# Moving two layer normalisations of a cross-attention stage to ScalarE, with a shorter routing step placed earlier on VectorE

## What was changed

ScalarE applies both normalisations as `scale * x + offset` in place of VectorE. GpSimd makes the offset, minus mean times inverse root, in one more operation for each tile and normalisation. On VectorE the routing of tile p-1 now stands ahead of the second residual addition of tile p. It reads the logits in PSUM directly, compares with the integer indices directly, and keeps the counts of the two choices apart, so that three of its small operations (copy of logits, cast of indices, addition of the choices) are gone. TensorE adds up the two choices instead, with twice as many small matrix products for the counts.

```diff
@@ ScalarE
             for p in CROSS_STEPS:
                 if has(p + 3):
+                    q = p + 3
+                    act.wait_ge(s_r1, q + 1)
+                    nc.scalar.activation(x_rows[:, q, :], acc[:, q, :], ACT.Identity, bias=off1[:, q:q + 1],
+                                         scale=rs1[:, q:q + 1]).then_inc(s_x1, 1)
+                if has(p - 1):
+                    q = p - 1
+                    act.wait_ge(s_r2, q + 1)
+                    nc.scalar.activation(x2[:, q, :], z2[q % 2][:, :], ACT.Identity, bias=off2[:, q:q + 1],
+                                         scale=rs2[:, q:q + 1]).then_inc(s_x2, 1)
@@ GpSimd
+            def root_and_offset(q, mv, rs, off, eps_and_root, done):
+
+                inv_root(rs[:, q:q + 1], mv[:, q, 1:2], eps_and_root, eps_and_root, 2 * q + 1, eps_ln[:, :])
+                pool.wait_ge(eps_and_root, 2 * q + 2)
+                nc.gpsimd.tensor_scalar(off[:, q:q + 1], mv[:, q, 0:1], rs[:, q:q + 1], -1.0, ALU.mult, ALU.mult
+                                        ).then_inc(done, 1)
...
-                    inv_root(rs1[:, q:q + 1], mv1[:, q, 1:2], s_e1, s_r1, q + 1, eps_ln[:, :])
+                    root_and_offset(q, mv1, rs1, off1, s_e1, s_r1)
...
-                    inv_root(rs2[:, p:p + 1], mv2[:, p, 1:2], s_e2, s_r2, p + 1, eps_ln[:, :])
+                    root_and_offset(p, mv2, rs2, off2, s_e2, s_r2)
@@ VectorE
-                if has(p + 3):
-                    q = p + 3
-                    dve.wait_ge(s_r1, q + 1)
-                    nc.vector.tensor_scalar(x_rows[:, q, :], acc[:, q, :], mv1[:, q, 0:1], rs1[:, q:q + 1],
-                                            ALU.subtract, ALU.mult).then_inc(s_x1, 1)
...
-                if has(p - 1):
-                    q = p - 1
-                    dve.wait_ge(s_r2, q + 1)
-                    nc.vector.tensor_scalar(x2[:, q, :], z2[q % 2][:, :], mv2[:, q, 0:1], rs2[:, q:q + 1],
-                                            ALU.subtract, ALU.mult).then_inc(s_x2, 1)
...
+                if has(p - 1):
+
+                    q = p - 1
+                    dve.wait_ge(s_rt, q + 1)
+                    nc.vector.max(best[:, q, :], ps_x1[:, 0:E]).then_inc(s_sort, 1)
+                    dve.wait_ge(s_sort, q + 1)
+                    nc.vector.max_index(best_at[:, q, :], best[:, q, :], ps_x1[:, 0:E]).then_inc(s_at, 1)
+                    dve.wait_ge(s_at, q + 1)
+                    tt(pick[:, q, :, :], numbers[:, None, 0:E].to_broadcast([P, 2, E]),
+                       best_at[:, q, 0:2, None].to_broadcast([P, 2, E]), ALU.is_equal).then_inc(s_pk2, 1)
+                    dve.wait_ge(s_pk2, q + 1)
+                    tt(sofar[:, q + 1, :, :], sofar[:, q, :, :], pick[:, q, :, :], ALU.add).then_inc(s_both, 1)
                 if has(p):
                     dve.wait_ge(s_wcd, p + 1)
                     dve.wait_ge(s_x1b, p + 1)
+                    if p >= 2:
+                        dve.wait_ge(s_x2, p - 1)
                     tt(z2[p % 2][:, :], ps_x[:, 0:HID], acc[:, p, :], ALU.add).then_inc(s_z2, 1)
...
-                if has(p - 1):
-                    (the routing as it was: copy, max, max_index, cast, is_equal, add of both, add to sofar)
@@ TensorE
-                    pe.wait_ge(s_both, 2 * q + 2)
-                    pe.wait_ge(s_lg, q + 1)
+                    pe.wait_ge(s_both, q + 1)
+                    pe.wait_ge(s_at, q + 1)
                     if q == TT - 1:
 
                         pe.wait_ge(s_x2T, TT)
-                        mm(ps_s[:, 0:E], ones[:, :], sofar[:, TT, :], start=True, stop=True).then_inc(s_tot, 1)
-                    mm(ps_x1[:, E:2 * E], ones[:, :], sofar[:, q, :], start=True, stop=False)
-                    mm(ps_x1[:, E:2 * E], before[:, :], both[:, q, :], start=False, stop=True).then_inc(s_cnt, 1)
+                        for k in range(2):
+                            ins = mm(ps_s[:, 0:E], ones[:, :], sofar[:, TT, k, :], start=(k == 0), stop=(k == 1))
+                        ins.then_inc(s_tot, 1)
+                    for n, (of, rows) in enumerate(((ones, sofar), (before, pick))):
+                        for k in range(2):
+                            ins = mm(ps_x1[:, E:2 * E], of[:, :], rows[:, q, k, :], start=(n == 0 and k == 0),
+                                     stop=(n == 1 and k == 1))
+                    ins.then_inc(s_cnt, 1)
```

More of the change, by code:

```diff
@@ L67, in decoder_layer @@
         eps_ln = sb("eps_ln", [P, 1])
+        off1 = sb("off1", [P, TT])
+        off2 = sb("off2", [P, TT])
         x_rows = sb("x_rows", [P, TT, HID])
@@ L95, in decoder_layer @@
         base = sb("base", [P, E])
-        logit = sb("logit", [P, TT, E])
         best = sb("best", [P, TT, E])
@@ L100, in decoder_layer @@
         pick = sb("pick", [P, TT, 2, E])
-        both = sb("both", [P, TT, E])
-        sofar = sb("sofar", [P, TT + 1, E])
+        sofar = sb("sofar", [P, TT + 1, 2, E])
         pos = sb("pos", [P, TT, E])
@@ L226, in decoder_layer @@
         s_pms, s_ms, s_rms = sem("squares_summed"), sem("mean_square"), sem("rms_ready")
-        s_z1, s_b1, s_m1, s_e1, s_r1 = sem("z1"), sem("bn1"), sem("mv1"), sem("eps1"), sem("rstd1")
+        s_z1, s_b1, s_m1, s_e1, s_r1 = sem("z1"), sem("bn1"), sem("mv1"), sem("eps_and_root1"), sem("off1_ready")
         s_x1, s_x1b = sem("x1_ready"), sem("x1_plus_bias")
-        s_z2, s_b2, s_m2, s_e2, s_r2 = sem("z2"), sem("bn2"), sem("mv2"), sem("eps2"), sem("rstd2")
+        s_z2, s_b2, s_m2, s_e2, s_r2 = sem("z2"), sem("bn2"), sem("mv2"), sem("eps_and_root2"), sem("off2_ready")
         s_x2 = sem("x2_ready")
@@ L236, in decoder_layer @@
         s_xot, s_xoT, s_wcd = sem("xo_turned"), sem("xoT_ready"), sem("wc_done")
-        s_x2t, s_x2T, s_rt, s_lg = sem("x2_turned"), sem("x2T_ready"), sem("router_done"), sem("logits_ready")
+        s_x2t, s_x2T, s_rt = sem("x2_turned"), sem("x2T_ready"), sem("router_done")
         s_sort, s_at, s_ch, s_pk2 = sem("logits_sorted"), sem("places_found"), sem("choice_numbers"), sem("choice_made")
@@ L453, in _ @@
                 if has(p + 3):
+                    q = p + 3
[7 more added lines that the diff above has]
+                                         scale=rs2[:, q:q + 1]).then_inc(s_x2, 1)
+                if has(p + 3):
                     act.wait_ge(s_x1t, p + 4)
@@ L568, in _ @@
                            allow_small_or_imprecise_dtypes=True).then_inc(s_rc, 1)
-            nc.gpsimd.memset(sofar[:, 0, :], 0.0).then_inc(s_rc, 1)
+            nc.gpsimd.memset(sofar[:, 0, :, :], 0.0).then_inc(s_rc, 1)
             nc.gpsimd.memset(ident[:, :], 0.0).then_inc(s_cm, 1)
@@ L984, in _ @@
             tt(ratio[:, :], best[:, :, 1], best[:, :, 0], ALU.subtract).then_inc(s_dif, 1)
+            nc.vector.tensor_copy(chosen[:, :, :], best_at[:, :, 0:2]).then_inc(s_ch, 1)
+            dve.wait_ge(s_ch, 1)
             tt(lower[:, :], chosen[:, :, 0], chosen[:, :, 1], ALU.is_lt)
```

## The computation

```python
x = _layernorm(x + attention(x))                 # 16 heads of 128, causal with decay
x = _layernorm(x + cross_attention(x, ctx, ctx)) # 16 heads of 16, softmax over 64 keys, then @ Wc.T + bc
x = _layernorm(x + mixture(x))                   # 8 experts, top 2 of softmax(x @ Wg.T), inner width 704
...
def _layernorm(x, axis=-1, eps=1e-05):
    m = jnp.mean(x, axis=axis, keepdims=True)
    v = jnp.var(x, axis=axis, keepdims=True)
    return (x - m) / jnp.sqrt(v + eps)
```

## The kernel as it stood

| what | before |
|---|---|
| median time | 607.6 us |
| profiled execution: its own time | 607.48 us |
| its span | 605.7 us |
| cross stage in the trace, about | 318 to 408 us |
| starts of the eight output products (L1265) | 336.2, 342.95, 350.86, 358.81, 366.72, 374.34, 380.80, about 387.8 us |
| 343.4 to 350.8 us: busy PE / DVE / ACT / POOL | 6.66 / 6.56 / 2.77 / 2.22 us of 7.40 |
| 358.1 to 365.5 us: the same | 6.62 / 6.65 / 3.28 / 5.68 us of 7.40 |
| 387.8 to 400.0 us: the same; granted clock | 5.44 / 4.91 / 0.38 / 7.61 us of 12.20; 0.65 |
| GpSimd, second step of an inverse root (L599) | 0.56 us each |
| GpSimd, operations on two or four columns (L597, L615, L618) | 0.19 to 0.25 us each |
| last count matrix products: L1241, L1242, L1243 | 0.60, 0.43, 0.44 us |

### Its profile

One profiled execution on the slowest core, in us unless ns is written; L12 is line 12 of the kernel. 1 busy time (PEld: TensorE's weight loads), 2 busy tenths in 40 slices (PEclk: granted clock), 3 DMA queues, 4 the chain that ended last, 5 costly groups with the idle time before them and its releaser, 6 DMA issues.

```text
span 605.7 us, 10107 instructions
## 1 busy us (share of the span) xinstructions
PE 541.9 (89%) x3458; PEld 443.8 (73%) x3459; DVE 272.3 (45%) x581; ACT 180.6 (30%) x337; POOL 127.6 (21%) x179
## 2 busy tenths in 40 slices
PE   4699999999999999999986989678999999999940
PEld 3588989899898998989884667465677666767630
DVE  7626364543626345363537887451222122222236
ACT  2245343333443344343313443102122121212100
POOL 6412120210211121020133355640000000000164
PEclk9699999999999999999998999979999999999985
DMA  7102020020201002038999656620303313001133
GB/s 192 43 1 88 2 86 0 0 87 0 87 0 58 29 0 87 0 105 195 351 347 335 227 186 211 199 90 17 131 27 127 124 35 130 26 26 35 32 99 122
DMA packets 41496, 59.59 MB, mean 98 GB/s; under 512 B 9216, under 2 KB 33792, under 8 KB 40448
## 3 DMA queue, kind: packets, MB, share of 16 engines
q1 hardware_dynamic: 34032, 49.71, 25.7%
q10 hardware_dynamic: 5904, 5.38, 2.8%
q0 software_dynamic: 1536, 4.20, 2.2%
HBM read 36.72 MB, written 22.54 MB: 98 GB/s over the span
## 4 chain that ended last, share of the span: by engine, by line
PE 71%; DVE 12%; issue 9%; POOL 4%; DMA 2%; ACT 0%; DVEq 0%; POOLq 0%; ACTq 0%
PE ps_qkgv L1059 16%; PE ps_qkgv L1292 16%; PE ps_y L1311 9%; PE ps_qkgv L1071 8%; PE ps_y L1108 7%; PE ps_o L1093 4%; PE ps_s L1082 3%; DVE wo_s L779 2%; PE ps_s L1324 2%; PE ps_y L1265 1%; DVE slope L683 1%; POOL y_got L646 1%; DVE w_l L702 1%; PE ps_y L1170 1%; PE ps_y L1221 1%
## 5 line engine op out<-in xcount | busy, mean ns | idle before, releaser
L1292 PE MATMUL ps_qkgv<-w,xtT 128*128 x320 | 98.2, 460 | 1.3 <-issue 0.7
L587 POOL TENSOR_TENSOR sq_acc<-sq_acc,o_sq 128x512 f32<-128x512 f32 x32 | 47.2, 1474 | 243.7 <-ACT o_sq L420 237.3
L1292 PEld LDWEIGHTS ps_qkgv<-w,xtT 128*128 128x128 f32 x320 | 59.2, 190 | 31.4 <-issue 1.8
L1059 PE MATMUL ps_qkgv<-xh,w_l 128*128 128x512 f32 x192 | 65.9, 425 | 12.4 <-DVE w_l L702 12.4
L1007 DVE TENSOR_TENSOR hid<-act_h,ps_qkgv 128x352 f32<-128x352 f32 x40 | 20.9, 521 | 87.9 <-ACT act_h L515 87.9
L1059 PE MATMUL ps_qkgv<-xl,w_h 128*128 128x512 f32 x192 | 60.2, 395 | 0.0
L1311 PE MATMUL ps_y<-w,hidT 128*128 x240 | 59.1, 388 | 1.1 <-ACT hidT L530 1.1
L1059 PE MATMUL ps_qkgv<-xh,w_h 128*128 128x512 f32 x192 | 59.7, 392 | 0.0
L729 DVE TENSOR_TENSOR pT<-ps_s,decay 128x512 f32<-128x512 f32 x32 | 22.1, 690 | 71.9 <-PE ps_s L1082 71.9
L1311 PEld LDWEIGHTS ps_y<-w,hidT 128*128 128x128 f32 x240 | 42.4, 189 | 12.4 <-issue 8.0
L1059 PEld LDWEIGHTS ps_qkgv<-xl,w_h 128*128 128x128 f32 x192 | 36.4, 190 | 8.3
(11 more groups left out here) (203 smaller groups left out, 939.0 us busy)
## 6 DMA issues: line engine op xcount, KB each, us to landing
w<-in_w SPq DMA_DIRECT2D x8, 1408.0 KB, 6.3
x_sorted<-zero SPq DMA_DIRECT2D x1, 8192.0 KB, 26.1
y_sorted<-zero SPq DMA_DIRECT2D x1, 8192.0 KB, 50.9
w_raw<-in_wa SPq DMA_DIRECT2D x16, 384.0 KB, 3.5
w<-in_w2a SPq DMA_DIRECT2D x8, 640.0 KB, 3.9
xt_rows<-x_sorted ACTq DMA_DIRECT2D x21, 128.0 KB, 2.0
y_sorted<-y_rows ACTq DMA_DIRECT2D x20, 128.0 KB, 1.7
wv_raw<-in_wv SPq DMA_DIRECT2D x8, 256.0 KB, 2.9
```

The costliest lines, as they stand in the source:

```text
L587: nc.gpsimd.tensor_tensor(half, half, o_sq[s % 2][:, :], ALU.add).then_inc(s_sqa, 1)
L1059: ins = mm(bank[:, :], w[:, k, which, :], x[:, k, toks], start=(i == 0), stop=(i == len(passes) - 1))
L1292: ins = mm(sc_all[:, 2 * c + g, 0:HB], xtT[par][:, k, :], w13[:, bass.ds(at, 1), k, col:col + HB].rearrange("p a n -> p (a n)"), start=(k ...
```

## Measured

Run time went up by 1.1%.

The changed kernel takes 614.29 us (median of five executions, 613.71 to 617.88) against 607.6 us before: a ratio of 1.0108 with a 95% interval from 1.0073 to 1.0143, about 6.6 us slower.

The account below looks back on a forecast made before the run. It took TensorE as almost the limit in the cross stage's full steps and GpSimd as the chain at the end. Terms -1.6 + 0.6 - 0.3 + 0.5 + 0.5 + 0.65 + 1.4 - 0.6, about +1.2 us, gave 608.8 us, range 605.2 to 610.6.

Parts of the forecast that it names:

- -1.6 at the start: Cross stage start: VectorE no longer waits 1.34 us for the inverse root before each first normalisation; with smaller gains, -1.6 us.
- three times -0.35: Full steps: ScalarE, free at 362.02, has the tile ready near 362.45, so TensorE goes on about 0.35 us earlier.
- -0.8 at the sixth output product: Sixth output product: its wait of about 0.8 us for the second normalisation on VectorE should go.
- +0.5 for two offsets: End of the cross stage: GpSimd is the chain, and two offsets there give +0.5 us.
- 0.5 in each of five steps: TensorE's full order: doubled count products add about 0.5 us in each step from the third tile on.
- 0.65 and 1.4: Last counts at a lower clock: about +0.65 us for the seventh tile, +1.4 us for the total and the eighth.
- -0.6 us for the routing: At the end, beside the last counts: three small VectorE operations fewer, -0.6 us.
- The full steps, +0.2 us each: Three full steps of the cross stage: earlier tile and added count products together give +0.2 us each.
- a delay of the addition by some 0.7 us: VectorE: routing ahead of the residual addition delays it by some 0.7 us, but its consumers have more slack.
- -0.3, +0.5 and 0 us for the last three steps: Late cross-stage steps: sixth -0.3 us with its normalisation wait gone, seventh +0.5 us; no term for the eighth.
- +1.95 us from there on: End of the stage: two offsets +0.5, last counts +0.65 and +1.4, three fewer VectorE operations -0.6 us.
- The rival named: Full steps: count products slip into TensorE's waits, three steps give 0.4 us each, time near 605; faster had chance 0.27.

## Looking back

### Why the prediction was wrong

The prediction was 608.8 us, range 605.2 to 610.6, with a time within 0.3% of the kernel before as the likeliest. The kernel takes 614.29 us.

**The main cause.** The two normalisations on ScalarE, with offsets from GpSimd, cost about 6 us. The forecast had priced each at some 0.43 us from a ScalarE that is free; it took 0.60 us, after 0.28 us for its offset, and the first of the two stood behind two evictions and an exponential in ScalarE's queue. With them alone put back on VectorE and all else as changed, the kernel takes 608.06 us, 6.2 us less; the ratio to the kernel before falls from 1.0108 to 0.9979, which is 7.8 us. With the counts by two products in both kernels the normalisations cost 5.5 us by the ratio and 6.0 us by the medians. The doubled count products cost 2.7 to 5.0 us by the ratios, 3.4 to 3.6 us by the medians and 3.5 to 3.7 us by the traces. The earlier and shorter routing alone gains about 4.0 us (604.71 us against 608.75 us before beside it; 3.4 us by the traces).

Sorted in the same way, the forecast had some -3 us for the normalisations (-1.6 at the start, three times -0.35, -0.8 at the sixth output product, +0.5 for two offsets), +4.5 us for the counts (0.5 in each of five steps, then 0.65 and 1.4) and -0.6 us for the routing. The counts were roughly right in size. The normalisations came out with the wrong sign (measured with the routing already moved, which had shortened the wait that they were to save), and the gain of the routing, which was missed, made up for a part of that: without this luck the forecast would have been further off.

**The start of the stage, -1.6 us forecast, +1.05 us measured.** This step failed most. It said that VectorE, freed from waiting for the inverse root, would begin its next maximum 1.34 us earlier; the maximum began 0.57 us later, at 328.63 us. It needs the scores of its tile, and TensorE's order has the turn of that normalised tile and three dummy products ahead of these scores. The tile came later than before, although VectorE had its statistics 1.3 us earlier: GpSimd did an addition first that needs the first normalised tile, added 0.28 us and a gap for each offset, and ScalarE took 0.60 us where VectorE took 0.41 us. Then the dummy products and the scores ran at a granted clock of 0.51 from 325 to 330 us (0.84 before). With the second normalisation alone put back on VectorE the same chain ran at 0.76 in that stretch, its scores took 0.71 us instead of 1.17, and the start was 19.39 us instead of 19.93; so about half of the +1.05 us is the clock. An estimate from the rows: at a clock of 1.00 the scores would have been there at about 326.6 us, before VectorE finished its own work at 326.93 us, and much of the forecast gain at this place would have come; no run shows that. In every kernel that has the first normalisation on VectorE, the first output product comes 18.85 to 18.88 us after the last addition of the attention stage; with it on ScalarE, 19.39 to 21.10 us.

**The full steps, +0.2 us each forecast.** An earlier tile (-0.35 us) and twice the count products (+0.5 us) were set against each other. That was right where it was done: the turn of the tile begins 0.25 us earlier after the output product (3.75 us against 4.00), the rest of the step is 0.4 us longer, and the steps to the third and the fourth output product are 0.16 and 0.13 us longer than before. The step to the second was left out, and it grew by 0.71 us, because ScalarE's queue now sets it. The step to the fifth grew by 1.19 us; TensorE's granted clock fell to 0.66 within it (366 to 371 us). With the second normalisation alone put back on VectorE the same step took 8.08 us instead of 9.10, at a clock of 1.00, so about 1.0 us of it is read as the clock.

**What the balanced sum hid.** The forecast took from the moved routing only a delay of the addition by some 0.7 us without consequence (measured 0.33 us: 1.50 us after the output product against 1.17). It did not see that the moved routing alone would let VectorE deliver the tile in time: with normalisations on VectorE and counts by two products, the steps to the third and fourth product take 7.15 and 7.05 us, not 7.9. The move to ScalarE gave away that gain, since the tile stood there behind two evictions and an exponential; with the normalisation placed ahead of the second exponential, the first three steps were together 1.5 us shorter.

**The last steps and the end.** Forecast were -0.3, +0.5 and 0 us for the last three steps and +1.95 us from there on; measured were -0.18, +0.68, +0.70 and +2.05 us. The forecast had no term for the step to the eighth output product; it put the chain at the end on GpSimd. From the sixth output product on, 1.95 + 0.5 us of forecast stand against 2.75 + 0.68 us. The terms were there, but small: a second normalisation through GpSimd and ScalarE takes 1.58 us from root to tile against 1.01 us, where only 0.25 us for the offset had been counted. The shorter routing did bring 0.54 of its 0.6 us: 0.93 us against 1.47 us from the first of its operations to the end of the last (the cast of the indices is now done once for all tiles, behind the loop).

**The rival named** (the count products hidden in waiting time, the steps keeping VectorE's time) did not happen: the products stand on TensorE's chain with 0.79 us in a full step.

### What to carry to other kernels

An operation that is moved from a full engine to an emptier one should be costed with its real operands and from its place in the new engine's queue: what stands ahead of it there, and what extra step must feed it. When a change has several parts that all act on one wait, cost each part alone against the best of the others, for one part may already have removed the wait that another pays to avoid. And before an engine is called freed, ask what its next instruction needs; if that comes through a third engine's fixed order, the old wait is still there.

### What the runs showed of the hardware

A ScalarE activation of 128x256 took 383 ns as a copy out of PSUM with fixed scale and 600 ns with scale and bias read from memory, and the difference alone is half of VectorE's whole normalisation (0.41 us).

TensorE's granted clock fell in one kernel's profiled execution and not in that of a close relative. Stretches of the changed kernel's trace (from and to, length, busy time and instructions of PE, PEld, DVE, ACT, POOL, then granted clock, DMA share, GB/s):

```profile
366.00:371.00 5.00, 5.00 (x33) 4.25 (x30) 3.32 (x10) 1.63 (x5) 3.34 (x6) 0.66 0.75 298
...
415.00:420.00 5.00, 4.43 (x11) 2.67 (x11) 0.24 (x3) 1.75 (x3) 0.00 (x0) 0.66 0.09 26
```

The same view of the kernel with both normalisations on VectorE:

```profile
366.00:371.00 5.00, 4.94 (x85) 3.99 (x84) 4.15 (x10) 2.26 (x6) 2.95 (x10) 1.00 0.83 305
...
415.00:420.00 5.00, 3.31 (x16) 2.17 (x15) 1.00 (x3) 1.32 (x3) 0.00 (x0) 1.00 0.09 26
```

A share of 0.66 over five us is a mixture of the two levels, 1.2 and 2.4 GHz. From the first to the second turned tile of the expert stage the trace has 5.83 to 5.84 us in five kernels, and 7.23, 7.53 and 8.91 us in the changed kernel, the one with only the second normalisation on VectorE, and the one with counts by two products. All three have the first normalisation on ScalarE, but so has the kernel with that normalisation earlier in the queue, and it shows 5.83 us. In all of these kernels TensorE had stood still for about 5 us before the last tiles were counted, and 14 dummy products of 7.7 to 8.5 us in all came behind these counts. What made the clock fall in one and not in another was not isolated. It goes with the spread of the changed kernel's executions over 4 us: the longest (617.88 us) has the lowest mean granted clock, 0.948, and the other four have 0.952 to 0.960.
